# Narrow products of a graph-attention layer read their moving operand several times, 48 columns instead of 8 or 24

## The chip, the cores and the metric

The kernel runs on one core of one Trainium2 chip. The metric is the device time of one execution in microseconds (us); the time of a kernel is the median of its runs. TensorE (PE) multiplies a stationary operand of up to 128 by 128, loaded first, with a moving operand of some number of columns; the result goes to PSUM. Its clock has two levels, 1.2 and 2.4 GHz; the profile shows the granted clock as 0.50 and 1.00. VectorE (DVE), ScalarE (ACT), GpSimd (POOL) and the DMA queue of SyncE (SP) work beside it and meet it at semaphores.

## The reference

Four graph layers, each behind a layer norm and a relu and added to the residual stream, work on 256 nodes of 512 channels and 8192 edges. The change lies in the second layer, graph attention with 8 heads. Its logits and its softmax over the edges of one target node are what the changed lines compute:

```python
e_src = jnp.einsum('ehd,hd->eh', h_src, a_src)
e_dst = jnp.einsum('ehd,hd->eh', h[dst], a_dst)
e = jax.nn.leaky_relu(e_src + e_dst, NEG_SLOPE)
e = e * (1.0 + et_emb[edge_type])
e = e * edge_weight[:, None]
e_max = jnp.zeros((n, h_), x.dtype).at[dst].max(e)
e = jnp.exp(e - e_max[dst])
e_sum = jnp.zeros((n, h_), x.dtype).at[dst].add(e)
alpha = e / (e_sum[dst] + 1e-10)
msg = h_src * alpha[:, :, None]
out = jnp.zeros((n, h_, d_), x.dtype).at[dst].add(msg).reshape(n, h_ * d_)
```

The third layer needs, for each edge, a filter of 512 values that depends on no node (a two-layer network of the edge's 20 radial values). The kernel computes it ahead, between the steps of the second layer.

## The kernel before, in words

The 8192 edges are 64 tiles of 128; the 256 nodes are two halves of 128 (NH = 2). Gathers and scatters are products with one-hot matrices: `DT16` and `ST16` hold, for each node half, the one-hots of target and source with nodes on the partitions, `EN16` those of the target with edges on the partitions, all bf16. A float32 table of 8 heads is split into three bf16 parts, so that a moving operand has 3 x 8 = 24 columns. In the second layer, from 52 to 300 us of the span, the order on PE is written out by hand:

1. **Logits** (lines 888 to 910, eight chunks of eight tiles). For each tile four products of 24 columns, two with `ST16` (L896) and two with `DT16` (L899), accumulate into one spot of a PSUM bank. A spot is 24 columns wide and begins every 32 columns (`PART`). After each chunk PE does one float32 product (L905) and, between the chunks, 12 filter tiles. DVE makes the one-hots of a chunk (`l1a_onehots`) and sums the three parts out of PSUM (L1387).
2. **The maximum over the edges of a node**, found digit by digit, four digits of 8 bits (k = 0 to 3; lines 927 to 934). For each digit DVE writes weighted digit columns into `W2S_16` in four batches (L1452, `l1b_digits`); PE sums them per node (`sums`, L918, 128 products of 64 columns for k = 0 and of 128 columns after); DVE finds the largest digit of each node (L1475 to L1481, semaphore `l1b_dig`); PE brings it back to the edges (`to_edges`, L925, 128 products of 8 columns into bank 2); DVE compares it with each edge's own digit (L1444, semaphore `l1b_match`), which opens the next digit. The fourth has no such return: in its place the whole maximum goes to the edges with 24 columns (L938, again L925), and DVE reduces it (L1492, L1496).
3. **Filter tiles** (`filter_tile`, L853 to L856) are four products of 512 columns each; ACT evicts each tile (L584) and SP stores it. `filter_hidden` (L839) begins a group of four tiles, ACT and DVE (L1352) finish the hidden layer. The list `FILTER_R` places them: around each `to_edges` stand three tiles ahead and two behind.
4. **Exponential and denominator.** ACT loads its table and takes the exponential (L608) once it has evicted its last filter tile and DVE has subtracted the maximum; DVE splits it in three (L1374 to L1378); PE does one `gather` and then 128 products of 24 columns with `EN16` (L959) into banks 2 and 3.
5. **The message loop** follows: 64 tiles of gather and scatter (L772, L773), 512 columns each.

The rest of the kernel (third and fourth layer) has no line of the change. Each engine works through its own list in order, so what stands ahead of a line on its engine delays it. Some lines of `to_edges` and of what calls it:

```python
for k in range(0, NDIG - 1):
    sums(k)
    filter_tiles(FILTER_R[2 * k], FILTER_R[2 * k + 1])
    pe.wait_ge(sem("l1b_dig"), k + 1)
    to_edges(lambda t: bank(2)[:, t * HD:(t + 1) * HD], dig16).then_inc(sem("l1b_match"), 1)
    filter_tiles(FILTER_R[2 * k + 1], FILTER_R[2 * k + 2])
```

Of the kernel before, what the change touches and what calls it, by code (L numbers as in the profile page):

```python
# [25 lines left out]
P = 128  # L26
N = 256
NH = N // P
# [3 lines left out]
T = E // P  # L32
# [3 lines left out]
HD = 8  # L36
# [6 lines left out]
BANK = 512  # L43
# [7 lines left out]
PART = 32  # L51
# [6 lines left out]
def gnn_stack(nc, d, out, layers=4):  # L58

    with ExitStack() as ctx:  # L60
        sems = {}

        def sem(name):
            if name not in sems:
                sems[name] = ctx.enter_context(nc.semaphore(name))
            return sems[name]

        def sb(name, shape, dt=F32):
            return ctx.enter_context(nc.sbuf_tensor(name, shape, dt))
# [9 lines left out]
        def bank(k, n=1):  # L79
            return PS[:, k * BANK:(k + n) * BANK]  # L80
# [54 lines left out]
        NT = sb("NT", [P, 2 * NH, 3, HD], BF16)  # L135
# [4 lines left out]
        dig16 = sb("dig16", [P, NH, HD], BF16)  # L140
# [27 lines left out]
        def flat(t):  # L168

            names = "abcd"[:len(t.shape) - 1]  # L170
            return t[:].rearrange(f"p {' '.join(names)} -> p ({' '.join(names)})")
# [3 lines left out]
        EN16 = HT_16[:].rearrange("p (t n) -> p t n", t=T)  # L175
        DT16 = [MSG_16, flat(LW).bitcast(BF16)]
        ST16 = ST_16[:].rearrange("p (s h e) -> p s h e", s=2, h=NH)
# [5 lines left out]
        P24 = TAB_16[:, 4 * NH * C:4 * NH * C + 3 * T * HD].rearrange(  # L183
            "p (t w h) -> p t w h", t=T, w=3)
# [566 lines left out]
        def _(pe):  # L751
# [33 lines left out]
            for i in range(T // 2 // G):  # L785
# [3 lines left out]
                for t in range(i * G, i * G + G):  # L789
                    for k in range(2):  # L790
                        for h in range(NH):
                            m = pe.matmul(bank(h)[:, 0:N], EN16[:, t + k * (T // 2), h * P:(h + 1) * P],
                                          SN16[k][:, t], start=t + k == 0, stop=t + k == T // 2)
# [10 lines left out]
            for h in range(NH):  # L804
                for k in range(NH):
                    m = pe.matmul(bank(2)[:, 2 * h:2 * h + 2], adjT[:, k, h * P:(h + 1) * P], ones[:, 0:2],
                                  start=k == 0, stop=k == NH - 1)
# [3 lines left out]
            if layers > 1:  # L811
                pe.wait_ge(sem("l1_types"), 1)
                for g in range(T // NQ):
                    m = pe.matmul(bank(7)[:, g * NQ * HD:(g + 1) * NQ * HD], type_1h[:, g * P:(g + 1) * P],
                                  type_emb.rearrange("p a b -> p (a b)"), start=True, stop=True)
                m.then_inc(sem("l1_em_ps"), 1)
            for part in range(2):
                pe.wait_ge(sem("l0_hW"), part + 1)
                for h in range(NH):
                    for k in range(NH):  # L820
                        m = pe.matmul(bank(h), adjT[:, k, h * P:(h + 1) * P], hWs[part][:, k, :],
                                      start=part + k == 0, stop=part + k == NH)
            m.then_inc(sem("l0_ps"), 1)
            if layers > 1:
                pe.wait_ge(sem("in_L1_Wn"), 16)
                pe.wait_ge(sem("l1_a"), 1)
                for k in range(KC):
                    for j in range(KC):
                        m = pe.matmul(bank(2)[:, 64 + k * 2 * HD:64 + (k + 1) * 2 * HD], LW[:, j, k * P:(k + 1) * P],
                                      A_sd[:, j * 2 * HD:(j + 1) * 2 * HD], start=j == 0, stop=j == KC - 1)  # L830
                m.then_inc(sem("l1_wa_ps"), 1)
            def filter_hidden(g):

                pe.wait_ge(sem(f"in_rbf{g % 2}"), 16 * (g // 2 + 1))
                if g:
                    pe.wait_ge(sem("f_y"), g)
                if g > KT:
                    pe.wait_ge(sem("f_ev"), loop_tile(8 * (g - KT) - 5) + 1)
                pe.matmul(hidden_bank(g), Wf1[:], fT[:, g % 2], start=True, stop=True).then_inc(sem("f_h_ps"), 1)  # L839
# [18 lines left out]
            def filter_tiles(t0, t1):  # L858

                for t in range(t0, t1):  # L860
                    filter_tile(t)
                    if t % G == G - 1 and t // G + 2 < KP:
                        filter_hidden(t // G + 2)

            if layers > 1:
# [3 lines left out]
                for q in range(2):  # L869
                    pe.wait_ge(sem("turned"), 2 * TURNS.index("n1") + q + 1)  # L870
                    for h in range(NH):
                        for k in range(2 * q, 2 * q + 2):
                            m = pe.matmul(bank(5 + h)[:, 0:2 * HD], hT[:, k, h * P:(h + 1) * P], Wa[:, k],
                                          start=k == 0, stop=k == KC - 1)
# [5 lines left out]

                def spot(k, t):

                    return bank(k)[:, t * PART:t * PART + 3 * HD]

                fl = lambda a: a.rearrange("p a b -> p (a b)")


                for c in range(NCH):
                    pe.wait_ge(sem("l1a_onehots"), c + 1)
                    if c >= 3:  # L890
                        pe.wait_ge(sem("l1a_red"), c - 2)
                    for j in range(CE // P):
                        t = c * (CE // P) + j
                        o = spot(c % 3, j)
                        for h in range(NH):
                            pe.matmul(o, ST16[:, c % 2, h, j * P:(j + 1) * P], fl(NT[:, h]),  # L896
                                      start=h == 0, stop=False)
                        for h in range(NH):
                            m = pe.matmul(o, DT16[h][:, t * P:(t + 1) * P], fl(NT[:, NH + h]),  # L899
                                          start=False, stop=h == 1)  # L900
                    m.then_inc(sem("l1a_ps"), 1)
                    if c == 0:
                        pe.wait_ge(sem("in_L1_W"), 16)
                    h, k = divmod(c, KC)
                    m = pe.matmul(bank(5 + h), hT[:, k, h * P:(h + 1) * P], L1W[:, k], start=k == 0, stop=k == KC - 1)  # L905
                    if c == NCH - 1:
                        m.then_inc(sem("l1_h_ps"), 1)
                    if c == 0:
                        filter_hidden(1)
                    filter_tiles(FILTER_A[c], FILTER_A[c + 1])  # L910

                def sums(k):
                    nq = uppers(k)
                    for b in range(NB):
                        pe.wait_ge(sem("l1b_digits"), k * NB + b + 1)
                        for t in range(b * QT, (b + 1) * QT):
                            for h in range(NH):
                                m = pe.matmul(bank(h)[:, 0:nq * HD], EN16[:, t, h * P:(h + 1) * P],  # L918
                                              digits[:, 0:nq, t * HD:(t + 1) * HD], start=t == 0, stop=t == T - 1)
                        m.then_inc(sem("l1b_sum"), 1)  # L920
                def to_edges(out, table):

                    for t in range(T):
                        for h in range(NH):
                            m = pe.matmul(out(t), DT16[h][:, t * P:(t + 1) * P], table[:, h], start=h == 0, stop=h == 1)  # L925
                    return m
                for k in range(0, NDIG - 1):
                    sums(k)
                    filter_tiles(FILTER_R[2 * k], FILTER_R[2 * k + 1])
                    pe.wait_ge(sem("l1b_dig"), k + 1)  # L930
                    to_edges(lambda t: bank(2)[:, t * HD:(t + 1) * HD], dig16).then_inc(sem("l1b_match"), 1)
                    filter_tiles(FILTER_R[2 * k + 1], FILTER_R[2 * k + 2])
                sums(NDIG - 1)
                filter_tiles(FILTER_R[6], FILTER_R[7])
# [21 lines left out]
                pe.wait_ge(sem("l1_p24"), 1)  # L956
                for t in range(T):
                    for h in range(NH):
                        m = pe.matmul(bank(2 + h)[:, 0:3 * HD], EN16[:, t, h * P:(h + 1) * P], fl(P24[:, t]),  # L959
                                      start=t == 0, stop=t == T - 1)  # L960
                m.then_inc(sem("l1_den"), 1)

# [33 lines left out]
            if layers > 2:  # L996

                pe.wait_ge(sem("h_ready"), NORMS.index("n2") + 1)
                for h in range(NH):
                    for k in range(4):  # L1000
                        src = Hn[:, h, 0:F] if k == 0 else Hn[:, h, F + k - 1:C:3]
                        m = pe.transpose(bank(3 + h)[:, k * P:(k + 1) * P], src, ident[:])
# [3 lines left out]
                for h in range(NH):  # L1006
                    pe.wait_ge(sem("turned"), 2 * TURNS.index("n2") + h + 1)
                    for k in range(4):
                        m = pe.matmul(bank(5 + h)[:, k * F:(k + 1) * F], hT[:, k, h * P:(h + 1) * P],
                                      Win[:, min(k, 1)], start=True, stop=True)  # L1010
# [50 lines left out]
                for h in range(NH):  # L1061
                    pe.wait_ge(sem("l2_agg"), h + 1)
                    for k in range(8):
                        m = pe.transpose(bank(4 + k // 2)[:, (k % 2) * N + h * P:(k % 2) * N + h * P + P],
                                         l2_agg[:, h, k], ident[:])
# [3 lines left out]
                for k in range(2):  # L1069
                    m = pe.matmul(bank(4)[:, 0:N], W1sv[:, 0, k], aggT[:, k], start=k == 0, stop=k == 1)  # L1070
# [3 lines left out]
                for c in range(3):  # L1074
                    for k in range(2):
                        m = pe.matmul(bank(5 + c)[:, 0:N], W1sv[:, 1, k], aggT[:, 2 + 3 * k + c],
                                      start=k == 0, stop=k == 1)
# [3 lines left out]
                for h in range(NH):  # L1081
                    for k in range(4):
                        m = pe.matmul(bank(h)[:, k * F:(k + 1) * F], SV[:, k, h * P:(h + 1) * P],
                                      W2sv[:, min(k, 1)], start=True, stop=True)
                m.then_inc(sem("l2_ps"), 1)
            if layers > 3:
# [85 lines left out]
                for h in range(NH):  # L1172
                    for k in range(KC):
                        m = pe.matmul(bank(4 + h), hT[:, k, h * P:(h + 1) * P], LW[:, KC + k, :],  # L1174
                                      start=False, stop=k == KC - 1)
                    m.then_inc(sem("l3_u_ps"), 1)
                pe.wait_ge(sem("in_L3_W4"), 16)
                for h in range(NH):
                    pe.wait_ge(sem("l3_u"), h + 1)
                    for k in range(KC):  # L1180
                        m = pe.transpose(bank(h)[:, k * P:(k + 1) * P], UA[0][:, h, k * P:(k + 1) * P], ident[:])
                    m.then_inc(sem("turned_ps"), 1)
                    pe.wait_ge(sem("turned"), 2 * TURNS.index("n3u") + h + 1)
                    for k in range(KC):
                        m = pe.matmul(bank(2 + h), hT[:, k, h * P:(h + 1) * P], WN[:, k, :],  # L1185
                                      start=k == 0, stop=k == KC - 1)
# [603 lines left out]
```

## Time and profile before

| what | value |
|---|---|
| median of 3 runs | 1010.72 us (1010.17 to 1012.48) |
| time of the profiled execution | 1010.28 us |
| its span | 1008.2 us |
| PE busy | 927.0 us (92%) |
| DVE busy | 662.4 us (66%) |
| ACT busy | 447.4 us (44%) |
| mean granted clock of PE | 0.96 |
| the same from 46 to 185 us | 0.82 |

The span runs from the first to the last instruction that the profiler recorded; 2.1 us of the execution lie around it. Two things are to be kept apart in this profile. A busy PE row says that a product is in flight, not how many columns stream; a product of 8 columns shows 166 ns from start to end, although the next one starts long before. So rates are read from start to start, or from counts of products in a stretch. And the column PEclk of a stretch is the mean of the clock's two levels there, so 0.50 is a stretch wholly at 1.2 GHz.

### The profile page before, as it was taken

The page shows a single profiled execution, that of the slowest core. Times are in us where ns is not written, and L with a number is a line of the kernel's source. Part 1 is how long each engine was busy: PE and PEld are TensorE (multiplying, and loading weights), DVE is VectorE, ACT ScalarE, POOL GpSimd, SP SyncE. Part 2 cuts the span into 40 slices and gives each one's busy share as a digit, 9 for nine tenths or more (in the row PEclk, how much of TensorE's full clock was granted, in tenths as well). Part 3 has the DMA queues.
Part 4 walks back from the last instruction along what each step waited for, and adds up shares of the span by engine and source line. Part 5 has one row for each costly group of instructions (what it writes and reads, how often), then busy time and mean ns, then how long its engine had stood idle before and what let it go on. Part 6 is the DMA issues. An engine that isn't in the chain of part 4 may idle for free.

```text
span 1008.2 us, 13631 instructions
## 1 busy us (share of the span) xinstructions
PE 927.0 (92%) x5060; PEld 721.4 (72%) x5060; DVE 662.4 (66%) x1432; ACT 447.4 (44%) x793; POOL 195.9 (19%) x149
## 2 busy tenths in 40 slices
PE   5798998999987899999998599999999999999995
PEld 3566776888865677777765458888888888888862
DVE  8788765577775798888998645455554455544424
ACT  6434233444444767776765223333433333333321
POOL 1000002344425456755662000000000000000000
PEclk9969798899997999999999799999999999999998
DMA  7112123100002333333322200000000000030000
GB/s 272 42 52 88 56 88 126 74 1 1 0 5 84 98 106 116 117 105 114 116 84 74 73 21 12 21 11 11 11 11 11 11 11 11 11 136 1 1 1 21
DMA packets 26599, 55.57 MB, mean 55 GB/s; under 512 B 4302, under 2 KB 4834, under 8 KB 25382
## 3 DMA queue, kind: packets, MB, share of 16 engines
q1 hardware_dynamic: 26534, 54.71, 16.5%
q8 instruction: 40, 0.66, 0.3%
q14 instruction: 25, 0.20, 0.1%
HBM read 37.38 MB, written 17.32 MB: 54 GB/s over the span
## 4 chain that ended last, share of the span: by engine, by line
PE 43%; DVE 10%; ACT 1%; issue 0%; DVEq 0%
PE PS L1105 12%; PE PS L1122 6%; PE PS L1121 6%; PE PS L1120 6%; PE PS L772 3%; PE PS L773 3%; DVE MSG L1576 3%; PE PS L766 2%; PE PS L1108 1%; PE PS L1107 1%; DVE U L1568 1%; DVE U L1563 1%; DVE U L1572 1%; DVE U L1565 1%; PE PS L1185 1%; PE PS L1174 1%
## 5 line engine op out<-in xcount | busy, mean ns | idle before, releaser
L772 PE MATMUL PS<-MSG,EN 128*128 128x512 f32 x512 | 205.0, 400 | 14.9 <-DVE MSG L1576 14.3
L773 PE MATMUL PS<-MSG,EN 128*128 128x512 f32 x512 | 200.5, 392 | 0.0
L772 PEld LDWEIGHTS PS<-MSG,EN 128*128 128x128 f32 x512 | 96.4, 188 | 50.1 <-DVE MSG L1576 29.3
L773 PEld LDWEIGHTS PS<-MSG,EN 128*128 128x128 f32 x512 | 96.6, 189 | 19.3 <-issue 0.2
L727 ACT ACTIVATE MSG<-U 128x512 fp32r<-128x512 f32 x64 | 40.5, 632 | 156.1 <-DVE U L1679 156.1
L1674 DVE TENSOR_TENSOR HT<-U,HT 128x512 fp32r<-128x512 f32 x64 | 44.3, 692 | 97.7 <-ACT U L730 97.7
L1120 PE MATMUL PS<-W2S,HT 128*128 128x512 f32 x256 | 99.6, 389 | 0.0
L1121 PE MATMUL PS<-W2S,HT 128*128 128x512 f32 x256 | 99.6, 389 | 0.0
L1122 PE MATMUL PS<-W2S,HT 128*128 128x512 f32 x256 | 99.6, 389 | 0.0
L1674 DVE TENSOR_TENSOR MSG<-U,MSG 128x512 fp32r<-128x512 f32 x64 | 44.3, 693 | 82.5 <-ACT U L730 82.5
L462 POOL TENSOR_SCALAR ST<-src_row,node_col 128x512 fp32r<-128x512 uint8 x32 | 49.8, 1569 | 229.3 <-PE PS L925 164.3
L1576 DVE TENSOR_TENSOR MSG<-U,MSG 128x1024 fp32r<-128x1024 f32 x64 | 78.3, 1223 | 15.3 <-ACT MSG L665 15.2
L497 POOL TENSOR_SCALAR EN<-node_row,src_col 128x256 fp32r<-128x256 f32 x64 | 71.6, 1133 | 80.2 <-PE PS L773 80.2
L665 ACT ACTIVATE MSG<-U 128x1024 fp32r<-128x1024 f32 x64 | 67.9, 1061 | 30.5 <-PE PS L773 24.5
L727 ACT ACTIVATE HT<-PS 128x512 fp32r<-128x512 f32 x64 | 37.8, 590 | 81.3 <-PE PS L1122 55.3
L674 ACT ACTIVATE U<-U,Yv 128x128 f32<-128x128 f32 x192 | 63.0, 391 | 21.8 <-DVE U L1565 20.8
L1105 PE MATMUL PS<-ST,TAB 128*128 128x512 f32 x256 | 68.5, 389 | 2.0 <-DVE TAB L1662 2.0
L623 ACT ACTIVATE MSG<-U 128x512 fp32r<-128x512 f32 x64 | 40.5, 633 | 65.3 <-PE PS L773 59.2
L1506 DVE TENSOR_TENSOR U<-PS,L 128x512 f32<-128x512 f32 x64 | 44.3, 692 | 37.4 <-PE PS L773 37.4
L1105 PE MATMUL PS<-DT,TAB 128*128 128x512 f32 x256 | 68.4, 389 | 0.0
L462 POOL TENSOR_SCALAR DT<-dst_row,node_col 128x512 fp32r<-128x512 uint8 x32 | 61.1, 1921 | 0.0
L1105 PEld LDWEIGHTS PS<-ST,TAB 128*128 128x128 f32 x256 | 48.0, 188 | 12.8 <-DVE TAB L1662 2.8
(292 smaller groups left out, 1837.7 us busy)
## 6 DMA issues: line engine op xcount, KB each, us to landing
WN<-l_filter_w SPq DMA_DIRECT2D x64, 256.0 KB, 2.6
l_filter_w<-WN SPq DMA_DIRECT2D x32, 256.0 KB, 2.0
l_filter_w<-W2S SPq DMA_DIRECT2D x32, 256.0 KB, 2.0
L<-in_ea64T SPq DMA_DIRECT2D x32, 128.0 KB, 2.7
LW<-in_L_W1ab SPq DMA_DIRECT2D x1, 2048.0 KB, 7.7
WN<-in_L_W SPq DMA_DIRECT2D x2, 1024.0 KB, 5.4
LW<-in_L_W SPq DMA_DIRECT2D x1, 2048.0 KB, 9.9
WN<-in_L_WT SPq DMA_DIRECT2D x1, 1024.0 KB, 7.3
```

The source lines that it names most:

```text
L462: last = pool.tensor_scalar(dst[:, b, h], row_[:, g * GE:(g + 1) * GE], node_col[:, h:h + 1], None, ALU.is_equal)
L497: last = pool.tensor_scalar(EN[:, b, j], node_row[:], src_col[:, t:t + 1], None, ALU.is_equal)
L665: act.activation(MSG[:, q, 0], l2_m[:, q, 0:8].rearrange("p a b -> p (a b)"), ACT.Copy).then_inc(sem("l2_hi"), 1)
L727: act.activation(hi, x, ACT.Mish).then_inc(sem(f"l3{kind}_hi"), 1)
L772: pe.matmul(o, lhsT, hi, start=start, stop=False, skip_group_check=skip)
L773: return pe.matmul(o, lhsT, lo, start=False, stop=stop, skip_group_check=skip)
L1105: pe.matmul(bank(m), TAB[:, w, part, h, s], oh[:, b, h], start=w + h + part == 0, stop=False)
L1120: pe.matmul(o, HT[:, b, 0, c, s], W2S[:, 0, c], start=c == 0, stop=False)
L1121: pe.matmul(o, HT[:, b, 0, c, s], W2S[:, 1, c], start=False, stop=False)
L1122: m = pe.matmul(o, HT[:, b, 1, c, s], W2S[:, 0, c], start=False, stop=c == KC - 1)
L1576: tt(MSG[:, q, 1], l2_m[:, q, 0:8].rearrange("p a b -> p (a b)"), f(MSG[:, q, 0]), ALU.subtract).then_inc(sem("l2_lo"), 1)
L1674: tt(lo, l3_scratch(kind, n, j), f(hi), ALU.subtract).then_inc(sem(f"l3{kind}_lo"), 1)
```

## The change

The four kinds of narrow product (L896 and L899, L925 with 8 columns, L925 with 24, L959) get a moving operand that is read several times over: the table is given a further dimension of step zero, twice for 24 columns and six times for 8, so that 48 columns stream. The output becomes 48 columns wide with it. In the logits and in the return of the maximum the 24 surplus columns reach from one spot to column 16 of the next; the next tile's first product begins a new accumulation and writes there. In the return of a digit the output of tile t covers the 8 columns of tiles t to t + 5. The spot that is the last of a bank stays at 24 columns, and the last five tiles of a digit get narrower, so that nothing is written beyond the bank. The denominators' 24 surplus columns in banks 2 and 3 are read by nobody. No instruction, wait or transfer is added, removed or moved.

```diff
-                    return bank(k)[:, t * PART:t * PART + 3 * HD]
+                    return bank(k)[:, t * PART:t * PART + (2 if t < BANK // PART - 1 else 1) * 3 * HD]
+
+                def spread(o, table):
+
+                    width = table.shape[1]
+                    return table.unsqueeze(1).to_broadcast([P, o.shape[1] // width, width])
...
-                            pe.matmul(o, ST16[:, c % 2, h, j * P:(j + 1) * P], fl(NT[:, h]),
+                            pe.matmul(o, ST16[:, c % 2, h, j * P:(j + 1) * P], spread(o, fl(NT[:, h])),
                                       start=h == 0, stop=False)
                         for h in range(NH):
-                            m = pe.matmul(o, DT16[h][:, t * P:(t + 1) * P], fl(NT[:, NH + h]),
+                            m = pe.matmul(o, DT16[h][:, t * P:(t + 1) * P], spread(o, fl(NT[:, NH + h])),
                                           start=False, stop=h == 1)
...
-                            m = pe.matmul(out(t), DT16[h][:, t * P:(t + 1) * P], table[:, h], start=h == 0, stop=h == 1)
+                            m = pe.matmul(out(t), DT16[h][:, t * P:(t + 1) * P], spread(out(t), table[:, h]),
+                                          start=h == 0, stop=h == 1)
...
-                    to_edges(lambda t: bank(2)[:, t * HD:(t + 1) * HD], dig16).then_inc(sem("l1b_match"), 1)
+                    to_edges(lambda t: bank(2)[:, t * HD:min(t + 6, T) * HD], dig16).then_inc(sem("l1b_match"), 1)
...
-                        m = pe.matmul(bank(2 + h)[:, 0:3 * HD], EN16[:, t, h * P:(h + 1) * P], fl(P24[:, t]),
+                        o = bank(2 + h)[:, 0:2 * 3 * HD]
+                        m = pe.matmul(o, EN16[:, t, h * P:(h + 1) * P], spread(o, fl(P24[:, t])),
                                       start=t == 0, stop=t == T - 1)
```

## Rows read from the trace of the kernel before

**Rows 1.** The page's granted clock of PE in 40 slices of 25.2 us, tenths.
```profile
PEclk9969798899997999999999799999999999999998
```

**Rows 2.** Windows of PE: stretch, length, busy (products), granted clock, DMA share, GB/s.
```profile
46.60:66.80 20.20, 17.00 (x79) 0.50 0.03 10
...
105.05:107.80 2.75, 2.75 (x110) 1.00 0.62 233
108.10:114.10 6.00, 6.00 (x23) 0.50 0.16 55
...
127.34:130.50 3.16, 3.16 (x127) 1.00 0.37 126
...
149.18:152.10 2.92, 2.92 (x13) 0.50 0.00 0
164.00:165.70 1.70, 1.70 (x68) 1.00 0.43 165
166.10:167.29 1.19, 1.19 (x52) 0.50 0.06 14
...
175.92:179.30 3.38, 3.38 (x126) 0.50 0.97 402
179.40:182.80 3.40, 3.40 (x13) 0.50 0.54 202
```

**Rows 3.** Timeline of PE: first and last of 128 products of L925, k = 0.
```profile
105.05 0.18 PE L925 MATMUL PS<-dig,MSG 128*128 128x8 bf16 x1
...
108.26 0.17 PE L925 MATMUL PS<-dig,LW 128*128 128x8 bf16 x1
```

**Rows 4.** Windows of L918 with 64 columns: busy (products) of PE, of PEld, clock.
```profile
98.00:98.50 0.50, 0.50 (x24) 0.50 (x21) 1.00 0.00 0
98.00:99.00 1.00, 1.00 (x41) 1.00 (x38) 1.00 0.00 0
```

**Rows 5.** The same line at the lower clock, PE alone.
```profile
95.00:95.50 0.50, 0.50 (x14) 0.50 0.00 0
95.00:97.00 2.00, 2.00 (x42) 0.50 0.03 8
```

**Rows 6.** Timeline of PE: start, duration, idle before in brackets.
```profile
123.21 0.47 PE L853 MATMUL PS<-WF,EN 128*128 128x512 f32 x1
...
127.34 0.18 PE L925 MATMUL PS<-dig,MSG 128*128 128x8 bf16 x1
...
133.60 7.32 PE L918 MATMUL PS<-W2S,HT 128*128 128x128 bf16 x128 [0.96 <-DVE W2S L1452]
...
152.56 7.32 PE L918 MATMUL PS<-W2S,HT 128*128 128x128 bf16 x128
...
167.29 0.77 PE L853 MATMUL PS<-WF,EN 128*128 128x512 f32 x1
```

**Rows 7.** Timeline of DVE, with the waits for PE.
```profile
88.02 0.36 DVE L1387 TENSOR_REDUCE L<-PS 128x64 f32<-128x192 f32 x1 [1.57 <-PE PS L899]
...
123.44 0.42 DVE L1475 TENSOR_SCALAR U<-PS 128x256 int32<-128x256 int32 x1 [2.07 <-PE PS L918]
...
125.38 0.18 DVE L1481 TENSOR_SCALAR dig<-dig 128x16 bf16<-128x16 f32 x1
...
130.80 0.69 DVE L1444 TENSOR_TENSOR U<-V,PS 128x512 f32<-128x512 int32 x1 [4.44 <-PE PS L925]
...
151.49 0.69 DVE L1452 TENSOR_TENSOR W2S<-DT,U 128x1024 bf16<-128x1024 bf16 x1
...
169.34 1.11 DVE L1496 TENSOR_TENSOR L<-L,U 128x512 f32<-128x512 f32 x1
```

**Rows 8.** Timeline of ACT: the last filter tile and the table load ahead of the exponential.
```profile
170.40 0.69 ACT L584 ACTIVATE WN<-PS,ew 128x512 f32<-128x512 f32 x1 [0.33 <-PE PS L856]
171.10 1.28 ACT L606 ACT_TABLE_LOAD   x1
```

**Rows 9.** Timeline of PE: the denominators.
```profile
175.92 3.59 PE L959 MATMUL PS<-TAB,HT 128*128 128x24 bf16 x128 [0.75 <-DVE TAB L1378]
```

## The prediction

> **What bounds the kernel now.** The page's row of the granted clock [rows 1] was read first: over the 1008 us it stands at 9 in most slices, and at 6 to 9 in slices 3 to 8, which hold every line of the change. There the windows of PE were read stretch by stretch [rows 2], each cut where the work changes. The return of the first digit (L925, 8 columns) leaves PE no gap, 2.75 us busy of 2.75 at a clock of 1.00, and yet 108.10 to 114.10 stands at 0.50. The return of the second digit stays at 1.00. After that of the third, 149.18 to 152.10 is at 0.50 again, and the return of the maximum (24 columns) begins at 1.00 and is at 0.50 by 166.10. So three of four stretches of narrow products are followed by filter tiles and sums at half clock. The denominators (L959, 24 columns) run at 0.50 from their start, and 3.4 us of 512-column products behind them too. Last came the timelines, for what waits there: DVE waits for PE's sums at 123.44 (2.07 us) and for the second return at 130.80 (4.44 us) [rows 7], and PE came late to that return. In these places PE's clock sets the end; elsewhere in the digit steps DVE does.
>
> **What a product costs.** At full clock the 128 products of 8 columns start 25.3 ns apart ((108.26 - 105.05) / 127) [rows 3]. With 64 columns 17 more products lie in 0.5 us more, 29 ns each [rows 4]; with 128 columns it is 7.32 us less some 0.2 for the last one in flight, 55.6 ns [rows 6]. A column thus costs 0.42 ns, and 48 columns would take 29 - 16 x 0.42 = 22 ns, less than the 25.3 that even 8 columns take. I take 25.3, so nothing is added at full clock; the upper end is 29, the row of 64 columns. A moving operand of three dimensions is no new thing: L918 reads one. At half clock 64 columns take 53.6 ns (1.5 us by 28) [rows 5], 0.84 ns a column, so 48 take 40.2 where the 24 of L959 take 26.7 (3.59 us less 0.18, by 128) [rows 9].
>
> **Logits.** The first chunk lies in the stretch at 0.50 that ends at 66.8 [rows 2]. Its 32 products pay 13.5 ns each, **+0.43 us**, and nothing hides it: DVE's last logits wait 1.57 us for PE [rows 7]. The 224 later products run at full clock, +0 (at most 224 x 3.7 = 0.8).
>
> **First digit.** If 48 columns hold the clock, the 6.0 us at 0.50 [rows 2] become 3.0, and the sums of the second digit, of which half also ran low, start with DVE's first batch: 2.80 us after L1444, as 130.80 to 133.60 shows for the third digit [rows 6, 7]. The first return ends at 108.4 (108.26 + 0.17 [rows 3]), so their end comes at some 108.5 + 2.8 + 7.1 = 118.4, not 123.2 [rows 6]. DVE was done with its own work at 121.37 (123.44 - 2.07), so its wait goes: **-2.07**. The largest digit is then ready that much sooner, and PE, which reached L925 at 127.34 although the digit was there at 125.56 (125.38 + 0.18), now waits for it: with 0.06 for the semaphore **-1.72**. PE has 4.8 us in hand, so both are covered; late next is DVE's own chain of digit columns.
>
> **Third digit.** The sums of the fourth began at 152.56; its first batch was there at 152.18 (151.49 + 0.69) [rows 6, 7]. With two tiles at full clock ahead they begin at 152.23: **-0.33**; from there 7.1 us of sums bind as before.
>
> **The maximum.** Eight products of 512 columns follow at 167.29 [rows 6]; at 0.22 us each they end at 169.1, and ACT can evict the last tile at some 169.45 in place of 170.40 [rows 8]. The table load stands behind that, so the exponential starts 0.95 earlier, at 171.4; DVE's subtraction (169.34 + 1.11) is ready by then [rows 7]: **-0.95**.
>
> **Denominators.** PE idles before them and after too, so I leave them at half clock: 128 x 13.5 ns = +1.73. In return the stream has as many columns per ns as the 64-column sums, at 0.50 from 95 to 97 and at 1.00 by 98 [rows 4, 5], while L959 with 24 columns was followed by 3.4 us at 0.50 [rows 2]. If the clock now rises near its end, the next gather's four products take 0.22 us in place of 0.43, -0.83. Together **+0.9**. Ends: all at full clock -1.0, no earlier rise +1.73.
>
> What the rows show of the clock is that it fell in 8-column products without a gap [rows 2]. The Trainium skill ("TensorE: Matmul & The Clock Gate", section "Why this matters for your kernels") advises to keep TensorE busy without gaps so that it stays at the upper level. By that rule alone the return at 105.05 could not have lost the clock, more columns would change nothing, and the sum would be that of the second rival below. The trace does not agree with it, so I go by the rows.
>
> **Sum.** 0.43 - 2.07 - 1.72 - 0.33 - 0.95 + 0.90 = -3.74. Against the profiled execution (1010.28: span 1008.2 and 2.1 around it) that is 1006.5; the median of the runs is 0.44 higher, by which it would be 1007.0. I say **1006.8**. The rest of the kernel moves forward as a whole: from the message loop on it is a chain of PE and DVE, and no transfer of it was waited for.
>
> **Rivals.**
> 1. *The gain makes gaps, and the clock falls in them.* With PE ahead it waits about 1 us for the second digit, and 1.2 us for the maximum already. For it: such gaps grow. Against it: an idle of 0.96 us before the third sums [rows 6] cost no clock. A return wholly at half clock pays 128 x 14.9 ns = 1.9, and with it part of two tiles or the -0.95; one such fall leaves some 2.1 of the gain away: 1008.9.
> 2. *The clock does not follow the columns*, so the change does not do what it is built to do. Then the falls stay where they are, and each wide product below full clock pays: +0.43, +1.73, and of the returns what lies behind a fall (52 products in the row of 166.10; few in the first, which is at 1.00 up to 107.80), some 60 x 14.9 ns = 0.9: **slower, 1013.3**. It decides if the clock stands at 0.50 right behind the first return. For it stands the second return, which kept 1.00 with 8 columns; against it that three of four lost it with PE never idle.
> 3. *A wide product costs more at full clock.* At 29 ns all 736 (224 and four returns of 128) pay 3.7 each, 2.7 in all, on the path: 1009.5.
>
> **Chances.** Forecast 0.58, rivals 0.22, 0.10, 0.10. About 0.2%, 2.0 us, is what a measurement here can tell from no change, so faster is below 1008.7. Faster: 0.54 of the forecast, 0.09 of the first rival, 0.02 of the third, 0.65. Same: 0.04, 0.13, 0.02 of the second, 0.08, together 0.27. Slower: the rest of the second, 0.08. The low end takes the denominators at full clock (1.9 less than in the sum) and a little for where later falls come (7 in slices 13 and 23 [rows 1]; the runs differ by 2.3 us): 1004.2. The high end takes the first and third rival in: 1010.2.
>
> **What would show it.** Right: 1.00 in the filter tiles behind all four returns; L925 still 25 ns from start to start; no wait of DVE at L1475 for the second digit; the wait at L1444 for that return 3.3 us or so in place of 4.44; L959 in some 5 us with the clock up near its end. Wrong: 0.50 behind a return, or a start-to-start of 29 ns.

## The result, and the profile after

The changed kernel takes **1006.82 us** (median of 15 runs, 1003.92 to 1009.62); the kernel before took 1011.45 on the same chips (15 runs). The ratio is 0.9967, with an interval of 0.9953 to 0.998: faster by 0.2 to 0.5%, some 3.3 us (the medians, 4.6 apart, lie at the edge of that interval). The profiled execution took 1006.88 us, which is 3.40 less than that of before. Lines of the attention moved by 5 or 7: L918 is now L923, L925 is L930, L959 is L966; on DVE L1444 is L1451, L1475 is L1482, L1374 to L1378 are L1381 to L1385.

The page's granted clock in 40 slices of 25.1 us, for [rows 1]:

```profile
PEclk9969998999998999999999799999999999999998
```

Slices 3 to 8 now read 6 9 9 9 8 9, where [rows 1] have 6 9 7 9 8 8. Which stretches these are is seen in the windows of PE (stretch, length, busy with products, clock, DMA share, GB/s), for [rows 2]:

```profile
105.45:108.60 3.15, 3.15 (x127) 1.00 0.55 207
108.70:118.90 10.20, 10.20 (x142) 1.00 0.16 58
123.77:126.90 3.13, 3.13 (x125) 1.00 0.29 105
142.50:145.50 3.00, 3.00 (x79) 0.50 0.22 87
146.90:148.80 1.90, 1.90 (x11) 1.00 0.03 9
161.31:164.50 3.19, 3.19 (x128) 1.00 0.25 93
164.60:166.50 1.90, 1.90 (x12) 1.00 0.00 0
169.90:176.30 6.40, 4.82 (x93) 0.50 0.98 391
176.70:179.90 3.20, 2.75 (x41) 1.00 0.20 72
```

The returns of the first and second digit and of the maximum hold 1.00, and so do the tiles and sums behind all four. The return of the third does not: PE idles 0.78 us ahead of it, and from its first products on the clock is 0.50. The denominators (from 172.77) begin at 0.50, but the clock comes up before their last products. Timelines of PE (start, duration, idle before it and who ended that):

```profile
105.45 0.20 PE L930 MATMUL PS<-dig,MSG 128*128 128x48 bf16 x1
...
108.64 0.17 PE L930 MATMUL PS<-dig,LW 128*128 128x8 bf16 x1
...
123.77 0.20 PE L930 MATMUL PS<-dig,MSG 128*128 128x48 bf16 x1 [0.60 <-DVE dig L1488]
...
142.37 0.22 PE L930 MATMUL PS<-dig,MSG 128*128 128x48 bf16 x1 [0.78 <-DVE dig L1488]
...
172.77 4.74 PE L966 MATMUL PS<-TAB,HT 128*128 128x48 bf16 x128 [1.58 <-DVE TAB L1385]
...
177.35 0.48 PE L772 MATMUL PS<-TAB,ST 128*128 128x512 f32 x1
...
179.92 0.50 PE L772 MATMUL PS<-MSG,EN 128*128 128x512 f32 x1 [0.46 <-DVE MSG L1518]
```

PE now waits for the second digit too; ahead of the third it waited 0.78 us in the kernel before as well:

```profile
145.94 0.18 PE L925 MATMUL PS<-dig,MSG 128*128 128x8 bf16 x1 [0.78 <-DVE dig L1481]
```

The timeline of DVE, for [rows 7], with two lines of other engines that the split of the exponential needs:

```profile
88.43 0.36 DVE L1394 TENSOR_REDUCE L<-PS 128x64 f32<-128x192 f32 x1 [1.57 <-PE PS L904]
...
121.66 0.42 DVE L1482 TENSOR_SCALAR U<-PS 128x256 int32<-128x256 int32 x1
...
127.23 0.69 DVE L1451 TENSOR_TENSOR U<-V,PS 128x512 f32<-128x512 int32 x1 [2.72 <-PE PS L930]
...
147.08 0.69 DVE L1451 TENSOR_TENSOR U<-U,PS 128x512 f32<-128x512 int32 x1 [3.96 <-PE PS L930]
...
157.24 0.42 DVE L1482 TENSOR_SCALAR U<-PS 128x256 int32<-128x256 int32 x1 [3.08 <-PE PS L923]
...
164.71 1.82 DVE L1499 TENSOR_REDUCE U<-PS 128x256 f32<-128x768 f32 x2 [3.46 <-PE PS L930]
164.89 6.36 POOL L462 TENSOR_SCALAR ST<-src_row,node_col 128x512 fp32r<-128x512 uint8 x4 [161.50 <-PE PS L930]
...
167.35 1.28 ACT L606 ACT_TABLE_LOAD   x1
...
169.31 0.52 DVE L1381 CAST TAB<-L 128x512 bf16<-128x512 f32 x1 [1.63 <-ACT L L608]
169.86 1.05 DVE L1382 TENSOR_TENSOR U<-L,TAB 128x512 f32<-128x512 f32 x1
```

The same places in the kernel before, where [rows 6] to [rows 9] don't have them:

```profile
149.43 0.69 DVE L1444 TENSOR_TENSOR U<-U,PS 128x512 f32<-128x512 int32 x1 [2.74 <-PE PS L925]
...
159.92 0.42 DVE L1475 TENSOR_SCALAR U<-PS 128x256 int32<-128x256 int32 x1 [3.41 <-PE PS L918]
...
167.48 1.82 DVE L1492 TENSOR_REDUCE U<-PS 128x256 f32<-128x768 f32 x2 [3.54 <-PE PS L925]
...
173.52 0.69 DVE L1375 TENSOR_TENSOR U<-L,TAB 128x512 f32<-128x512 f32 x1
...
182.91 0.48 PE L772 MATMUL PS<-MSG,EN 128*128 128x512 f32 x1
```

With these the 3.4 us can be followed place by place; each step is what the difference of the two starts gains or loses over the line above it:

| place | before | after | difference | step | forecast |
|---|---|---|---|---|---|
| last logits read | 88.02 | 88.43 | +0.41 | +0.41 | +0.43 |
| sums of the 2nd digit read | 123.44 | 121.66 | -1.78 | -2.19 | -2.07 |
| 2nd return read | 130.80 | 127.23 | -3.57 | -1.79 | -1.72 |
| 3rd return read | 149.43 | 147.08 | -2.35 | **+1.22** | 0 |
| sums of the 4th digit read | 159.92 | 157.24 | -2.68 | -0.33 | -0.33 |
| maximum read | 167.48 | 164.71 | -2.77 | -0.09 | 0 |
| exponential (1.28 behind L606 is issued) | 172.40 | 168.64 | -3.76 | -0.99 | -0.95 |
| denominators begin | 175.92 | 172.77 | -3.15 | **+0.61** | 0 |
| first scatter | 182.91 | 179.92 | -2.99 | **+0.16** | +0.90 |
| end of the span | 1008.2 | 1004.9 | -3.3 | -0.3 | 0 |

### The profile page after: what moved, and what is told of

Read it like the earlier page. It is cut to its first block, busy times and chain, and to the rows that moved or that the text cites. A ratio compares the mean times of both kernels' runs of the same rounds, so it can differ in the third digit from the quotient of the medians.

```text
span 1004.9 us, 13631 instructions
## 1 busy us (share of the span) xinstructions
PE 920.9 (92%) x5060; PEld 717.7 (71%) x5060; DVE 662.5 (66%) x1432; ACT 447.4 (45%) x793; POOL 195.9 (19%) x149
## 4 chain that ended last, share of the span: by engine, by line
PE 43%; DVE 10%; ACT 1%; issue 0%; DVEq 0%
PE PS L1112 12%; PE PS L1129 6%; PE PS L1128 6%; PE PS L1127 6%; PE PS L772 3%; PE PS L773 3%; DVE MSG L1583 3%; PE PS L766 2%; PE PS L1115 1%; PE PS L1114 1%; DVE U L1575 1%; DVE U L1570 1%; DVE U L1579 1%; DVE U L1572 1%; PE PS L1192 1%; PE PS L1181 1%
```

## The experiments

The first four ran together on one chip, beside 20 runs of the kernel before (1011.28).

**Only the digits wide.** The logits, the maximum and the denominators go back to 24 columns.

```diff
-                    return bank(k)[:, t * PART:t * PART + (2 if t < BANK // PART - 1 else 1) * 3 * HD]
+                    return bank(k)[:, t * PART:t * PART + 3 * HD]
...
-                        o = bank(2 + h)[:, 0:2 * 3 * HD]
+                        o = bank(2 + h)[:, 0:3 * HD]
```

> Only the three digit returns are 48 columns wide; logits, the return of the maximum and the denominators stay at 24. Theory (the clock follows the columns that stream): 1.00 in the filter tiles behind the first return, the wait of DVE for the second digit's sums gone, the second return 3.3 us or more sooner than before. The logits end at 88.0 us as before (0.4 sooner than in the changed kernel), the return of the maximum can lose the clock again, so the exponential comes up to 1 us later. Time 1007 to 1008.5, about 3 to 4 below the kernel before. Rival (the gain comes from the other wide products, or from the clock's chance places): 1011, no change.

1006.56 us, 0.9966 (0.9954 to 0.9977): the digits alone bring what the whole change brings. The return of the maximum, at 24 columns, loses the clock at 165.2 again, with 1.16 us of idle ahead of it as in the changed kernel, where it holds, and from its reading by DVE (167.05) to the exponential (171.81) it is 4.76 us, where the changed kernel has 3.93 and the one before 4.92. So that step of some 0.9 us belongs to the maximum's wide return. The split behind it takes 2.8 us here, as before, and not 3.4. The third return lost the clock here too (0.50 from 144.7), again with 0.78 us of idle ahead.

**Only the denominators narrow.** The second half of that diff alone.

> The changed kernel with the denominators back at 24 columns. Theory: their 128 products take 3.4 us and not 4.6, but the lower clock goes on behind them, over the gather and up to the first scatter, which begins 7.0 us after their start as in the kernel before (7.15 in the changed kernel); time within 0.5 us of the changed kernel, 1006.5 to 1007.5. Rival (the wide denominators are a plain loss of 1.7 us): the first scatter 5.4 us after their start, time 1005.

1004.37 us, 0.9939 (0.9925 to 0.9952). Its timeline of PE:

```profile
170.25 3.59 PE L966 MATMUL PS<-TAB,HT 128*128 128x24 bf16 x128 [1.75 <-DVE TAB L1385]
...
177.25 0.60 PE L772 MATMUL PS<-MSG,EN 128*128 128x512 f32 x1
```

From the denominators to the first scatter it is 7.00 us, with 48 columns 7.15: the wide denominators cost 0.2 us. But this profile is 2.67 us ahead of the changed kernel's at the first scatter (177.25 for 179.92), and 2.58 of that at the end of the logits already (85.85 for 88.43), where the two kernels are the same instructions; more on that at the tenth experiment.

**Eight columns, twice as many products.** The kernel before, with every return of a digit issued twice: PE stays busy twice as long, and no product gets wider.

```diff
+                    to_edges(lambda t: bank(2)[:, t * HD:(t + 1) * HD], dig16)
                     to_edges(lambda t: bank(2)[:, t * HD:(t + 1) * HD], dig16).then_inc(sem("l1b_match"), 1)
```

> The kernel before with each digit return done twice over, still 8 columns: twice as long without a gap, as few columns at a time. Theory (columns): the clock falls in each of the three returns, 0.50 in the tiles behind all three, the first return from about 3 us after its start on; 9.7 us of products more and some 2 us more at the lower clock, 1022 to 1024. Rival (the clock follows busy time alone): 1.00 behind all three returns, and with some 4 us won back 1016 to 1018.

1021.75 us, 1.0108 (1.0091 to 1.0125). Windows of PE:

```profile
105.20:107.50 2.30, 2.30 (x92) 1.00 0.71 273
107.90:111.60 3.70, 3.70 (x145) 0.50 0.03 8
131.00:134.90 3.90, 3.90 (x162) 1.00 0.25 86
135.30:137.30 2.00, 2.00 (x80) 0.50 0.00 0
153.30:155.30 2.00, 2.00 (x86) 1.00 0.02 7
155.70:159.20 3.50, 3.50 (x138) 0.50 0.09 32
```

All three returns lose the clock in their middle, with PE busy without a gap, and none has a gap right ahead of it. The second kept it in [rows 2], with half as many products. So being busy does not hold the clock in these products, and what the forecast took from the rows stands. The rule of the Trainium skill ("TensorE: Matmul & The Clock Gate", section "Why this matters for your kernels") to leave no gaps does not save these returns.

**Digits with 24 columns**, the rest as in the first experiment: `t + 3` in place of `t + 6` in `to_edges`.

> Only the digit returns are changed, to 24 columns (three readings). Theory (columns): the clock stands between the two known cases, and the rows of before leave open which: if 24 columns hold it, 1.00 behind the first return and a time as with 48 columns in the digits alone, 1007 to 1008.5; if not, falls as with 8 columns and 1010 to 1012. Rival (anything but columns): no difference from the kernel before, 1011.

1007.79 us, 0.9969 (0.9958 to 0.9981). Windows of PE:

```profile
109.60:111.50 1.90, 1.90 (x6) 1.00 0.01 5
125.90:128.00 2.10, 2.10 (x82) 0.50 0.02 6
146.50:149.50 3.00, 3.00 (x14) 0.50 0.02 5
```

24 columns hold the clock behind the first return, and lose it inside the second (which starts at 124.56, behind 0.60 us of idle) and the third. 48 held it through the second, in eight profiles with the same idle ahead. This costs little: at 24 columns the products of the second return start 26.7 ns apart at 0.50, those of the first 25.1 ns at 1.00, and DVE read the second return 40.2 us behind the last logits, with 42.8 before and 38.8 in the changed kernel. In these 1.4 us lies also a fall of the clock ahead of the first return, which this profile has and the changed kernel's above has not; the two were not told apart.

The next four shared a chip (17 runs of the kernel before, 1011.32).

**The changed kernel again**, for its scatter; no edit.

> The changed kernel itself once more, beside the next three on one chip, with a second profile in which the clock falls in other places. Theory: ratio to the kernel before as measured, 0.995 to 0.998; the clock can fall in a return only where a gap or float32 products stand ahead of it, never in the middle of one as with 8 columns.

1005.19 us, 0.9951 (0.9936 to 0.9965). The clock held in all four returns, the third among them, but fell at 99.7, in a gap ahead of a filter tile:

```profile
100.05 0.79 PE L853 MATMUL PS<-WF,EN 128*128 128x512 f32 x1 [2.38 <-DVE EN L1359]
```

So the fall in the third return belongs to an execution, not to the kernel: there are several gaps, and which of them costs the clock differs from run to run. (The gap shown stands in the kernel before too, 2.37 us, where the clock stayed up.)

**POOL held back.** Half of the one-hots that POOL makes behind the maximum wait until DVE has split the exponential.

```diff
+                if g == 1:
+                    pool.wait_ge(sem("l1_p24"), 1)
```

> The changed kernel; GpSimd's second group of one-hots waits until DVE has split the exponential. Theory (DVE's split was stretched by GpSimd's work beside it): the five steps of the split take 2.8 us as in the kernel before, not 3.4, the denominators begin 0.6 us earlier after the exponential, time 0.6 lower. Rival (the stretch is something else): split still 3.4, no difference. The one-hots of the second group are needed four tiles later and are there in time under both.

1005.04 us, 0.9943 (0.9928 to 0.9958). Timelines of DVE and POOL (its lines stand two further down than in the changed kernel):

```profile
162.35 3.12 POOL L462 TENSOR_SCALAR ST<-src_row,node_col 128x512 fp32r<-128x512 uint8 x2 [158.96 <-PE PS L932]
...
166.78 0.43 DVE L1383 CAST TAB<-L 128x512 bf16<-128x512 f32 x1 [1.64 <-ACT L L610]
167.24 0.69 DVE L1384 TENSOR_TENSOR U<-L,TAB 128x512 f32<-128x512 f32 x1
...
169.67 3.10 POOL L462 TENSOR_SCALAR ST<-src_row,node_col 128x512 fp32r<-128x512 uint8 x2 [4.20 <-DVE TAB L1387]
```

The cast is back at 0.43 us and the subtraction at 0.69, the split at 2.8 us: the 0.6 us are shown to come from POOL's work. In the median they can't be told from nothing (1005.19 without the wait).

**Fillers.** PE gets products of 512 columns that nobody reads, in the gaps: 2, 3 and 4 ahead of the second, the third and the maximum's return, 10 behind the last filter tile, 5 behind the gather ahead of the denominators.

```diff
+                def filler(k, n):
+                    for _ in range(n):
+                        pe.matmul(bank(k), ones[:], BF2[:], start=True, stop=True)
...
+                    if k:
+                        pe.wait_ge(sem("l1_tab"), 1)
+                        filler(5, (0, 2, 3)[k])
                     pe.wait_ge(sem("l1b_dig"), k + 1)
```

> The changed kernel with products whose result nobody reads (512 columns each, into a free bank) put where PE waits: two and three ahead of the second and third return, four ahead of the return of the maximum, ten behind the last filter tile, five behind the first gather. Theory (the falls that are left come from PE's gaps): 1.00 from the sums of the first digit to the message loop, the third return 3.2 us and not 4.5, the denominators 3.3 us and the first scatter 5.1 to 5.5 us after their start; time 1003 to 1004.5. Rival (gaps have nothing to do with it): falls as before and up to 1 us lost, 1007 to 1008.

1003.0 us, 0.9925 (0.9905 to 0.9945). Its windows of PE, and then PE's timeline, where L966 has become L978:

```profile
122.00:142.00 20.00, 18.77 (x313) 1.00 0.20 75
142.00:164.00 22.00, 20.77 (x393) 1.00 0.19 74
164.00:182.00 18.00, 15.92 (x183) 1.00 0.55 205
```

```profile
170.41 3.38 PE L978 MATMUL PS<-TAB,HT 128*128 128x48 bf16 x128 [1.10 <-DVE TAB L1397]
173.63 0.48 PE L772 MATMUL PS<-TAB,ST 128*128 128x512 f32 x1
...
176.18 0.50 PE L772 MATMUL PS<-MSG,EN 128*128 128x512 f32 x1 [0.48 <-DVE MSG L1530]
```

With the gaps filled the clock stays up to the message loop. (It fell once ahead of them, from 99.5 to 103.0, in the gap of the run above, which has no filler.) The wait for the third return is 2.71 us, as before the change, and not 3.96; the denominators take 25 ns a product (3.22 us by 128), and it is 5.77 us to the first scatter, where 5.1 to 5.5 were expected. So in this stretch the gaps are what is left of the falls at 48 columns: in the three profiles with these fillers none is left, and in the five with wide denominators and no fillers the denominators always began at 0.50.

**Denominators narrow and POOL held back**, the edits of the second and the sixth experiment together.

> The changed kernel with the denominators at 24 columns and GpSimd's wait. Theory: the first scatter 7.0 us after the denominators' start, where the wide ones take 7.1 to 8.7 according to where the clock rises, so 0.9 below the changed kernel, and 0.6 from the split: 1005 to 1005.5. Rival (both hidden): 1006.8, as the changed kernel.

1002.27 us, 0.9916 (0.9901 to 0.9932), 2.9 us below the changed kernel on the same chip, with intervals that don't touch, and 2.7 below the lower end of what was expected: the denominators take 6.49 us to the scatter (7.0 expected), and the logits of this profile end early, at 85.91. One of the two best.

The last four shared a third chip (12 runs of the kernel before, 1011.57).

**Fillers and POOL held back.**

> The fillers and GpSimd's wait together, all wide products kept. Theory (the gaps and the stretched split are separate costs): full clock from the first digit's sums to the message loop, split 2.8 us, denominators 3.2 us; 0.6 below the fillers alone, 1001.5 to 1003, at or below the 24-column denominators with GpSimd's wait. Rival (they share their gain, since the split's end sets nothing while the fillers run): as the fillers alone, 1003.

1002.92 us, 0.9916 (0.9898 to 0.9933), the other best one. No fall from 98.1 to the message loop; 5.78 us from the denominators to the scatter. The two can't be told apart.

**The first logits chunk at 24 columns**, the rest as changed. In its stretch at 0.50 the wide products should cost 0.43 us; but profiles of kernels with a wide chunk had shown the clock up at 62 us rather than 67.

```diff
-                        o = spot(c % 3, j)
+                        o = spot(c % 3, j)[:, 0:3 * HD] if c == 0 else spot(c % 3, j)
```

> The changed kernel with the first chunk of the logits back at 24 columns; the other seven stay at 48. Theory of the prediction (it is a plain cost of 0.4 us): time 0.4 lower than the changed kernel, logits ending 0.4 sooner where the clock rises at the same place, about 67. Rival (the wide first chunk brings the rise of the clock forward in some runs, from 67 to 62, and so earns up to 2.5 us): in no profile a rise before 66, and a median some 0.5 to 1.5 above the changed kernel, 1006 to 1008.

> The kernel of x10 once more, for a second profile: where its clock falls before the logits (45.7 to 48.6 in the runs so far) and where it rises again. By the rival the rise is at 66 or later even where the fall lies at 47.8 or after, where the wide first chunk had it at 62; by the prediction's theory the rise comes at 62 there too.

1007.38 us, 0.9968 (0.9954 to 0.9982); the second, a single run, 1006.76. The logits ended at 88.36 and 88.21. Windows of PE, first of this kernel, then of the one with POOL held back, whose first chunk is wide:

```profile
61.80:67.80 6.00, 6.00 (x43) 0.50 0.13 52
```

```profile
61.80:67.80 6.00, 6.00 (x73) 1.00 0.25 96
```

The clock fell at 47.6 and 47.9 us, and the same stretch ran at 0.50 here and at 1.00 there. In five of seven profiles with a wide first chunk (and nothing added ahead of it) the logits ended at 85.8 to 86.2 us; in all six with a narrow one, that of before among them, at 87.9 or later. This points to the columns, but the wide ones fail twice (88.43 above; 88.59 with fillers and POOL held back), and the medians lie too close. The place of the fall goes with it as well: it lies at 47.9 to 48.5 in the five, at 46.7 and 46.8 in the two, and at 45.8 to 47.6 in the six. The second run was to show a narrow chunk behind a late fall, but its clock fell at 46.4. So no narrow chunk was seen behind a fall as late as those of the five, and columns and place are not told apart. It is not settled.

**Fillers ahead of the logits** (28 products of 128 columns, unread, in the gap there, on top of the ninth experiment), to have the clock up for all logits.

```diff
+                for _ in range(28):
+                    pe.matmul(bank(3)[:, 0:P], ones[:], ones[:], start=True, stop=True)
```

> The kernel of x9 and 28 more products of 128 columns that nobody reads, in the gap of PE ahead of the second layer's transposes (47.6 to 50.8 us). Theory (gaps lose the clock): the fall at 46 to 48 us is put off, the transposes and the float32 products after them run partly at full clock, the logits end 1 to 3 us sooner, time 999 to 1002. Rival (float32 products lose the clock as narrow ones do, whatever the gap): the fall comes at 50 to 55 at the latest, the rise at 62 to 67 as before, time within 0.5 of x9.

1005.1 us, 0.9934 (0.9916 to 0.9952): slower than without.

```profile
47.61 5.69 PE L835 MATMUL PS<-ones 128*128 128x128 f32 x28
```

They took 5.69 us in a gap of 3.2, and the logits ended at 90.34. Their size was not the fault: at 1.00 they start 111 ns apart, which is 3.1 us for 28. But the clock fell at 48.2, among them, and from there they start 213 ns apart. Windows of PE:

```profile
44.00:47.60 3.60, 3.60 (x34) 1.00 0.02 5
48.30:68.60 20.30, 20.30 (x93) 0.50 0.03 9
```

PE was busy without a gap from 44.0 us up to this fall and for the 20 us behind it, so here gaps are not the cause, and filling them was not enough. That speaks for the rival, float32 products, though the fall came earlier than it said and the time was 2.2 above the ninth experiment's. Wide bf16 products in that place were not tried.

## Why the prediction held, and which steps of it did not

**What held.** The clock falls in the 8-column returns, and in three of the four 48-column ones it stays up; the tiles and sums behind all four run at 1.00. In all eleven profiles with 48-column digits the first and the second return kept 1.00. Most alike are the returns of the maximum, with 1.1 to 1.2 us of idle ahead: all four with 24 columns lost the clock, and none of the seven with 48 and no fillers. A wide product costs no more at full clock: (108.64 - 105.45) / 127 = 25.1 ns in the first return, so the third rival's 29 ns are out. The second rival (the clock does not follow the columns) is out as well, by the profile and by the doubled returns. The terms of the first digit (-2.19 and -1.79 for -2.07 and -1.72), of the sums of the fourth (-0.33) and of the exponential (-0.99 for -0.95) came at the forecast size; DVE's wait at the sums of the second digit is gone, and what it waits for the second return is 2.72 us. The text's 3.3 was a slip: 4.44 less its own 1.72 is 2.72.

**The third return, forecast 0, came at +1.22.** The forecast let 48 columns hold the clock in all four returns. But PE waited 0.78 us for the digit, the clock went to 0.50 at 142.3, and 79 products took 3.00 us, 38 ns each, past the 29 ns that the prediction names as a sign of being wrong. This is the fall in a gap of the first rival, but not its reason: the gain did not make this gap, it stood in the kernel before. So the prediction's "three of four lost it with PE never idle" holds of the first return alone, as PE idled ahead of the third (0.78 us) and the maximum's (1.16 us). That 8 columns lose the clock without a gap rests on the first return and on the doubled ones.

The gap that the gain did open, 0.6 us ahead of the second return, cost no clock in any of the eight profiles that have it at 48 columns. Of the eight with 0.78 us ahead of a third return of 48 columns, five lost the clock there and three did not; of the three with fillers none did. That is few for this return alone; the denominators, which began at 0.50 in all five and at 1.00 in all three, agree. So a gap lets the clock fall here in some executions and not in others, and its length alone does not tell: the 0.96 us that I had set against the rival [rows 6] is still there and costs nothing. The fall cost less than the rival's 2.1 because the clock was back at 145.7 and the two tiles behind ran at 1.00.

**The split of the exponential, not in the forecast, came at +0.61.** I priced the maximum's step up to the exponential and took what follows as moved. But POOL's one-hots begin 0.18 us behind DVE's reading of the maximum in both kernels, and the exponential now comes 0.99 closer to that. Where it stayed at 4.8 to 4.9 us from it (before, and the three experiments with a narrow maximum), the split took 2.8 us; at 3.9 to 4.0 it took 3.4 in all six profiles without POOL's wait, and 2.8 in all four with it. So the maximum's wide return is worth some 0.4 us, not 0.95. Which resource the two share is not settled. The Trainium skill ("SBUF — State Buffer", section "SBUF: two separate sides") describes a port pair that goes to whichever starts first, a GpSimd operation or a two-operand one of DVE, for its whole length, while the other waits. By POOL's recorded spans, which are rough, the trace does not agree: the subtraction took 1.05 us beside POOL but ended at 170.91, with POOL's work running to 171.25 (164.89 + 6.36), and that of before, 0.69 at 173.52, lost nothing while POOL's row ran to 173.95 (167.66 + 6.29).

**The denominators, forecast +0.9, came at +0.16.** Right mechanism, one half mis-sized: the gather behind them gained what I had said (177.35 to 179.92 is 2.57 us, where 3.56 lay between 179.35 and 182.91 before, -0.99 for -0.83), but the products cost +1.15 (4.58 us from start to start for 3.43) and not +1.73, as the clock rose at 176.5 with some 35 of them to come. The four other profiles with 48 columns and no fillers give 7.39 to 7.52 us to the scatter, those with 24 columns 6.49 to 7.00: a cost of 0.15 to 1.0 us, and a gain only where the gaps are filled (5.77).

**The first chunk, +0.43, came at +0.41** in the profile shown. In others with a wide chunk the logits ended some 2 us sooner than before, where the clock rose early; whether the wide chunk earns that is open.

The misses, +1.22, +0.61 and -0.74, leave 1.1 us, and with -0.3 behind the first scatter and the small differences of the other terms the sum of -3.74 became -3.3 of the span. That the median of 1006.82 meets the forecast of 1006.8 is luck: two misses that cost and one that gave lie behind it, the 15 runs reach from 1003.92 to 1009.62, and 12 more of the same kernel have a median of 1005.19.

## What to carry to other kernels

Before giving PE more columns to hold its clock, look at what runs in the stretch behind the narrow products: the gain was there (a wait of DVE, a late eviction of ACT), not in the products, which at 1.00 cost the same 25 ns at 8 and at 48 columns. Once the columns hold the clock, the gaps that are left decide, old ones as much as those that the gain opens, so count the idle ahead of each narrow burst and try to fill it, or leave narrow what lies between idles (the denominators). Ahead of the logits, among float32 products, a filled gap did not hold the clock. A step that comes sooner may land beside another engine's work: price it together with what runs at its new place.

## What the runs showed of the hardware

Two executions of the same program lost the clock in different gaps (at 99.7 or at 142.3 us), and the stretch from the first scatter to the end, of which no experiment changed a line, took between 823.6 and 826.7 us over the fourteen profiles. So one profile is good for steps, not for a median to a microsecond; the 2 us by which narrow denominators seemed to win are of that size. Then, PE can be busy for 20 us without the clock coming up: 17.0 of 20.2 us in the kernel before [rows 2], and 20.30 of 20.30 with fillers ahead of the logits, mostly in float32 products. With a chunk of 48-column products in that stretch it was up some 5 us sooner in five profiles of seven, all five with a later fall than the other two and than every profile with a narrow chunk.
